# A 128-slot attention pipeline: the six middle iterations as a hardware loop instead of unrolled code

**Profile.** How to read it: one execution, slowest core, us unless ns; L and a number is a source line. 1 busy time by engine, 2 the same in 40 slices (tenths; PEclk the granted TensorE clock), 3 DMA queues, 4 the chain that set the end, 5 groups by cost and what they waited for, 6 DMA issues and landing times.

```text
span 2117.2 us, 70034 instructions
## 1 busy us (share of the span) xinstructions
PE 1943.7 (92%) x26048; PEld 1650.0 (78%) x26049; DVE 1442.9 (68%) x3384; ACT 1213.0 (57%) x3083; POOL 1080.9 (51%) x1592
## 2 busy tenths in 40 slices
PE   5999998998999999999999986999999997899997
PEld 4877877877877777877777765999999996677775
DVE  4577687687787786786786775444444444788886
ACT  3466466466465565565565553555555553677775
POOL 4455475475465565565564655040224002888884
PEclk9999999999999999999999996999999998899999
DMA  8501001001001001001000404121111112222220
GB/s 194 192 2 41 8 22 40 8 22 41 13 20 44 7 24 41 12 20 39 14 22 9 136 16 145 39 78 40 59 60 59 40 40 63 59 73 64 74 67 23
DMA packets 97247, 104.30 MB, mean 49 GB/s; under 512 B 23936, under 2 KB 88192, under 8 KB 96896
## 3 DMA queue, kind: packets, MB, share of 16 engines
q1 hardware_dynamic: 87936, 75.96, 11.9%
q0 software_dynamic: 8704, 25.19, 3.7%
q10 hardware_dynamic: 384, 0.01, 0.0%
HBM read 64.68 MB, written 36.44 MB: 48 GB/s over the span
## 4 chain that ended last, share of the span: by engine, by line
PE 73%; ACT 8%; DVE 7%; issue 5%; POOL 5%; DMA 1%; DVEq 0%; POOLq 0%; another core or an unknown queue 0%; ACTq 0%
PE ps_scores L1135 11%; PE ps_w L1148 10%; PE ps_scores L879 6%; ACT pt_all L1301 5%; PE ps_o L924 5%; PE ps_qk L807 5%; PE ps_w L971 4%; DVE mb L1555 4%; PE ps_qk L773 4%; PE ps_xv L712 3%; PE ps_w L937 3%; PE ps_qk L958 3%; PE ps_xv L958 3%; PE ps_scores L886 2%; PE ps_xv L791 2%
## 5 line engine op out<-in xcount | busy, mean ns | idle before, releaser
L1555 DVE TENSOR_REDUCE mb<-ps_scores 128x16 bf16<-128x2048 f32 x160 | 365.7, 2286 | 67.1 <-PE ps_scores L859 66.6
L1301 ACT ACTIVATE pt_all<-ps_scores 128x512 f32<-128x512 f32 x512 | 263.8, 603 | 47.3 <-PE ps_scores L886 44.3
L1399 ACT ACTIVATE tiles<-ps_scores,b1s 128x128 f32<-128x128 f32 x568 | 154.7, 384 | 202.8 <-PE ps_scores L1135 181.3
L1135 PEld LDWEIGHTS ps_scores<-tiles,w_now 128*128 128x128 f32 x2272 | 266.0, 193 | 4.8 <-issue 1.8
L1135 PE MATMUL ps_scores<-tiles,w_now 128*128 128x128 f32 x2272 | 266.5, 276 | 1.2 <-DVE tiles L1848 1.2
L2028 POOL TENSOR_TENSOR rstd<-ve,neghalf 128x1 f32<-128x1 f32 x192 | 107.2, 558 | 286.7 <-DVE ve L1581 272.3
L1148 PE MATMUL ps_w<-w_split,g_split 128*128 x1136 | 220.2, 347 | 8.0 <-DVE g_split L1867 5.5
L2005 POOL TENSOR_TENSOR qbd_all<-qT,consts 128x512 fp32r<-128x512 f32 x160 | 166.7, 1042 | 80.6 <-ACT kT L1287 72.0
L2012 POOL TENSOR_TENSOR lower<-lower,consts 128x512 fp32r<-128x512 f32 x160 | 167.0, 1044 | 72.7 <-DVE lower L1543 48.0
L1148 PEld LDWEIGHTS ps_w<-w_split,g_split 128*128 128x128 f32 x1136 | 175.5, 191 | 33.6 <-issue 9.0
L1314 ACT ACTIVATE xn<-yb,nb,rstd 128x256 f32<-128x256 f32 x160 | 95.9, 599 | 151.6 <-POOL nb L2035 148.7
(11 more groups left out here) (254 smaller groups left out, 4712.9 us busy)
## 6 DMA issues: line engine op xcount, KB each, us to landing
tiles<-sorted_x SPq DMA_DIRECT2D x72, 128.0 KB, 2.0
sorted_y<-tiles SPq DMA_DIRECT2D x71, 128.0 KB, 1.7
w_experts<-in_L_xattn_e_w SPq DMA_DIRECT2D x8, 1024.0 KB, 10.2
w_raw<-in_L_xattn_e_w POOLq DMA_DIRECT2D x8, 1024.0 KB
sorted_x<-zeros SPq DMA_DIRECT2D x8, 640.0 KB
ct_scratch<-cT SPq DMA_DIRECT2D x32, 128.0 KB, 1.8
x_scratch<-x2b_all SPq DMA_DIRECT2D x32, 128.0 KB, 1.7
arena<-x_scratch SPq DMA_DIRECT2D x32, 128.0 KB
```

The lines of the kernel that those rows point to most:

```text
L1135: last = mm(ps_s[:, 2 * par + j // 4, P * (j % 4):P * (j % 4 + 1)], w1_now[:, par, c, P * j:P * (j + 1)], xgT[par][:, c, :], start=c == 0, ...
L1301: nc.scalar.activation(pt[:, 4 * g:4 * g + 4, :].rearrange("p h q -> p (h q)"), ps_s[:, g, :], ACT.Exp, bias=bias, scale=LAYER[l]["scale"] ...
L1399: last = nc.scalar.activation(gT[:, j, :], ps_s[:, 2 * par + j // 4, P * (j % 4):P * (j % 4 + 1)], ACT.Gelu, bias=b1s[par][:, j:j + 1])
L1555: V.tensor_reduce(mb[:].rearrange("p (g r) -> p g r", g=BANKS)[:, :, 0:SLOTS], ps_s[:].rearrange("p g (h k) -> p g h k", h=SLOTS), AX_X, A ...
```

**Old kernel.**

| | before |
|---|---|
| time, median of 3 | 2140.07 us (2119.0 to 2148.53) |
| the profiled execution's own time | 2119.0 us |
| its span in the profile | 2117.2 us |
| instructions | 70034 |
| PE busy | 1943.7 us (92%) |
| PE weight load busy | 1650.0 us (78%) |
| DVE busy | 1442.9 us (68%) |
| ACT busy | 1213.0 us (57%) |
| POOL busy | 1080.9 us (51%) |
| instruction queues q8 and q14 | 2.62 MB and 0.52 MB, 0.5% and 0.1% of 16 engines' span |

**Task.**

```python
x = _L0_xattn_ref(ctx, ctx, x, mask, ...)   # attention, layernorm, relu feed-forward, layernorm
x = _L1_xattn_ref(ctx, x, ...)              # attention on ctx, layernorm
x = _L2_xattn_ref(x, ctx, ...)              # causal self attention, attention on ctx, 8 experts
x = _L3_xattn_ref(x, ctx, ctx, ...)         # windowed attention, gate, rms norm, centred
# in each attention block:
scores = einsum('bqhd,bkhd->bhqk', Q, K) * scale
a = softmax(mask(scores)); o = einsum('bhqk,bkhd->bqhd', a, V) @ wo
# in the experts:
h = gelu(einsum('td,edf->etf', x, w1) + b1); eo = einsum('etf,efd->etd', h, w2) + b2
```

**Modification.** The middle six iterations of the first stage, 96 of its 128 slots, become one hardware loop on each engine. Its first iteration and its last stay outside and unrolled, as they have branches of their own. The loop's code is emitted once and holds 16 slots; the iteration number `i` in it is a register.

```diff
@@ def slots(run, eng)
         def iteration(i, first, last):
             for tau in range(TPI + (ROUTE_TAIL if last else 0)):
                 run(i, tau, i * TPI + tau, first, last)
-        for i in range(ITERS):
-            iteration(i, i == 0, i == ITERS - 1)
+        iteration(0, True, False)
+        with hinted_loop(eng, ITERS - 1) as i:
+            iteration(i, False, False)
+        iteration(ITERS - 1, False, True)
```

**Predicted.** The prediction took PE's chain of waits to bound the first stage; 7 us for registers, 5 us for jumps and gain 0, about half of the sum taken, put 5 us on the median of 2140: 2145 us, between 2117 and 2172.

**Effect.** Slower: a run takes 3.6% more time than it did.

| | before | after |
|---|---|---|
| time, median | 2133.56 us (2119.0 to 2148.53, 4 runs) | 2208.95 us (2202.14 to 2223.04, 4 runs) |
| span of the profiled execution | 2117.2 us | 2201.1 us |
| ratio to before | | 1.0362, 95% interval 1.0269 to 1.0456 |

The account below looks back on a forecast made before the run.

Parts of the forecast that it names:

- What bounds the stage: First stage: the chain of waits runs mostly over PE, busy over nine tenths of the time; 9.6 us a slot.
- Nothing to gain from a shorter program: First stage's six looped iterations: the unrolled code keeps an even beat, no instruction-fetch stall to give back; gain 0.
- Registers cost at most 0.07 us a slot: First stage's looped slots: register work priced from the third stage, 9.36 against 9.29 us; 96 slots, 7 us at most.
- DVE's chain of four steps: On DVE, each step behind a counted wait: 1.52 us with constants, 1.51 us with registers; nothing lost.
- A jump costs 1 us at most: First stage's loop: five jumps back, body of 16 slots instead of 4, at most 1 us each, 5 us.
- The third stage's jump: Third stage, one jump back in four slots: some 0.28 us even if the whole 0.07 us came from the loop.
- The way to a slower kernel: First stage has more waits a slot; registers at 0.5 us a slot cost 48 us, 2188 us; over 2% slower 9%.

**Why the prediction was wrong.**

The prediction said 2145 us, 5 us over before, and the kernel took 2208.95 us, 75 us over. The main cause of the outcome is the work that a count in a register brings to the waits, arithmetic ahead of them and on DVE an increment behind some: with the code of the six iterations emitted in straight line and only the iteration number kept in a register the kernel took 2176.93 us against 2125.54, ratio 1.0235 (1.0215 to 1.0255). The second cause is the jump. The changed kernel's looped stretch, its 96 looped slots and one more on the way out, took 26 us more than the same stretch of that loopless kernel, for five jumps back and one exit, or 32 us when one disturbed iteration of the loopless kernel, 6 us longer than its other five, is counted like them. The slots of the changed kernel itself say the same: registers cost 43 us and jumps some 32.

- **What bounds the stage: half right.** It was said that PE carries the chain and is busy over nine tenths. It does, but with little to spare. A steady slot before is a ring of PE and ACT, 7.38 us; a second ring, from DVE's maxima reduction over PE's matmuls to DVE's layernorm and back, was about as long, and in the changed kernel it is the one that ends last, at 7.88 us. The prediction did not look at it. With DVE alone in the loop it was the longer one already, and the steady slot took 7.71 us, though DVE was busy for only 68% of the span. An engine's busy share did not say that its waits were free.
- **Nothing to gain from a shorter program: right.** The kernel before kept an even beat of 153.8 us an iteration, and looping POOL alone, or passing six loop heads in straight line (2120.13 us against 2118.84), gained nothing that can be told from noise. The two instruction queues moved 3.22 MB in the changed kernel and 3.14 MB before, for a program with five of eight iterations less in it, so the loop's code was fetched again on its passes.
- **Registers cost at most 0.07 us a slot: wrong, and the step that failed.** It was read from the third stage, which is a loop already: one of its slots takes 9.29 us, the mean of four 9.36. But both figures come from looped code with registers in it. Their difference can hold only the jump; what registers cost inside each slot is in both and cancels. The other row it rested on, DVE's chain of four steps at 1.52 us with constants and 1.51 with registers, was right and is still 1.51 us in the changed kernel, but its steps all wait for the same count, by plain waits. A little later in the slot the layernorm statistics and the aggregation each wait with an increment behind the wait, and each step went from 0.46 to 0.58 us; the step behind them, whose count is computed as well but has no increment, stayed at 0.22 us. So on DVE it is the increment, an instruction by itself between two dependent steps, that shows. PE has no such increments, and its share is smaller: with PE alone looped slots 1 to 14 grew by 2.8 us an iteration, with DVE alone by 3.7. Measured in the changed kernel, slots 3 to 14 grew by 0.16 to 1.26 us each, 0.44 us a slot over all 96.
- **A jump costs 1 us at most: wrong, mis-sized by five times.** With two iterations in the loop's body, three jumps less gave 16.4 us back, 5.5 us each. The jump has two parts, a stop of PE of 2.1 to 2.4 us with no wait that the profile shows, and then 5.5 us at a mean granted clock of 0.50 to 0.69. Both are PE's: with DVE alone looped no slot 0 grew. The third stage's jump, at most some 0.3 us, was no model for it: a pass of that loop executes 622 matmuls and as many weight loads on PE, a pass of the new one some 2190 of each. The Trainium skill, page "Runtime: NRT & Kernel Launch", section "Instruction fetch mechanics", gives PE's instruction memory as 128 KiB or 2048 instructions. An estimate from that page's figure is that the third stage's loop fits (about 1240 matmuls and weight loads) and the new one does not (about 4380). The traces agree as far as they go, no stop at the third stage's jumps and one at every jump of the first. The same section of the Trainium skill counts 256 instructions to a block and speaks of a window of two; by that estimate the third stage's jumps would stop PE too, and the trace, which decides, has no stop there. No run varied the body's length around either size.
- **The way to a slower kernel: right in mechanism, too cheap and with too small a chance.** It was priced at 0.5 us a slot for registers, 48 us, 2188 us, and given 9%. The registers cost 42 to 43 us. No row stood behind the 0.5 us, so that it came so near is luck. What it left out was the jumps, and those brought the time beyond it.

What stays open is PE's part of the longer slots at slots 8 to 10. With PE alone looped, ACT's first exponential starts 0.90 to 0.93 us behind PE's last group of score matmuls there, 0.43 us in the other steady slots and in the same slots before; POOL's own register work there is ruled out by the run with POOL alone looped, the scatters themselves are not. Why the register code of PE delays just these slots was not found. Open too is how the 43 us divide between arithmetic and increments: no run had the registers without the increments.

**What to carry to other kernels.**

When unrolled code becomes a loop, count the waits whose count has to be computed, those with an increment behind them first, and ask which of them lie on the ring that sets the beat or on one nearly as long, whatever the busy share of their engine; price them from an unrolled and a looped form of the same step, never from two figures of a loop. Price a jump of PE by the stop and by the slow clock behind it, and put more iterations in the body if a loop is needed: here that took back 16 of 75 us. Loop an engine alone where that costs nothing: POOL alone in the loop took 2115.23 us in its one execution, against 2118.84.

**What the runs showed that was not expected.**

- A jump back of PE with a prefetch hint at the loop's head still cost about 5 us: 20 matmuls ran, then nothing for 2.1 to 2.9 us, then the mean granted clock was 0.50 to 0.69 over 5.5 us. Falling out of the loop stopped PE too, for 2.9 to 3.3 us.
- A wait of DVE on its own previous step took 0.12 us more with its count computed in a register and an increment behind the wait, twice in each layernorm, and nothing more with the computed count alone; a hand-over from PE to DVE (from the start of PE's last projection matmuls to DVE's residual sum) took 1.16 us in place of 1.06.
- The losses of the engines nearly add up. A slot that took 7.38 us before took 7.54 with PE alone looped, 7.71 with DVE alone, 7.38 with POOL alone and 7.88 with all five engines looped. Over the looped stretch it is 51.2, 22.5 and -0.1 us against 74.7, of which one disturbed iteration with PE alone is 4.7 us; ACT and SP alone were not tried.
- A loop counter with one possible value leaves no register work at all, so a loop of one pass is no test of what registers cost.
